# Shared tiles split in the first GEGLU sample, LoRA products in fp32r passes, one linear layer moved to the tail

**Profiler page.** The page is one execution under the profiler, slowest core; times in us unless marked ns, Lnnn a source line. Parts: engine busy times, 40 slices in busy tenths (PEclk is TensorE's granted clock), DMA queues, the critical chain, the costliest instruction groups (busy, mean ns, idle before and its releaser), DMA issues.

```text
span 994.8 us, 12836 instructions
## 1 busy us (share of the span) xinstructions
PE 977.3 (98%) x4304; PEld 803.5 (81%) x4304; DVE 580.7 (58%) x819; ACT 447.6 (45%) x702; POOL 0.2 (0%) x4
## 2 busy tenths in 40 slices
PE   6999999999999999999999999999999999999997
PEld 5878778777888888888788888887888888888885
DVE  6787887665555545554555564555454555564554
ACT  3555655443444444444444444444344434443442
POOL 0000000000000000000000000000000000000000
PEclk9999999999999999999999999999999999999999
DMA  8532322111112211122111212111211121112000
GB/s 328 214 115 76 127 95 96 64 64 64 64 64 75 74 64 64 58 86 70 52 67 64 66 67 80 64 64 67 85 64 64 64 85 64 64 64 84 33 1 22
DMA packets 17429, 78.29 MB, mean 79 GB/s; under 512 B 3408, under 2 KB 3664, under 8 KB 17360
## 3 DMA queue, kind: packets, MB, share of 16 engines
q1 hardware_dynamic: 16928, 77.41, 22.2%
q10 hardware_dynamic: 432, 0.01, 0.0%
HBM read 73.23 MB, written 4.19 MB: 78 GB/s over the span
## 4 chain that ended last, share of the span: by engine, by line
PE 94%; DVE 3%; ACT 1%; issue 1%; DMA 0%; DVEq 0%; SPq 0%; ACTq 0%
PE ps_first L313 10%; PE ps_out L313 10%; PE ps_first L315 10%; PE ps_first L314 10%; PE ps_out L315 10%; PE ps_out L314 10%; PE ps_second L314 10%; PE ps_second L315 10%; PE ps_second L313 10%; PE ps_mix L313 1%; PE ps_mix L315 1%; PE ps_mix L314 1%; PE ps_mix L390 1%; DMA raw<-mix_w_in 0%; ACT hidden_hi L538 0%
## 5 line engine op out<-in xcount | busy, mean ns | idle before, releaser
L538 ACT ACTIVATE hidden_hi<-hidden 128x512 fp32r<-128x512 f32 x224 | 141.6, 632 | 339.3 <-DVE hidden L694 203.8
L621 DVE TENSOR_TENSOR hidden_lo<-hidden,hidden_hi 128x512 fp32r<-128x512 f32 x224 | 155.1, 693 | 156.5 <-ACT hidden_hi L538 156.5
L694 DVE SCALAR_TENSOR_TENSOR hidden<-ps_second,top_w,gated 128x512 f32<-128x512 f32 x128 | 96.1, 751 | 167.7 <-PE ps_second L315 161.9
L529 ACT ACTIVATE gated<-ps_first 128x512 f32<-128x512 f32 x192 | 114.9, 598 | 168.4 <-PE ps_first L315 168.4
L621 DVE TENSOR_TENSOR ring_lo<-raw,ring_hi 128x768 fp32r<-128x768 f32 x160 | 153.2, 957 | 6.1 <-ACT ring_hi L502 0.3
L502 ACT ACTIVATE ring_hi<-raw 128x768 fp32r<-128x768 f32 x160 | 133.1, 832 | 0.0
L313 PE MATMUL ps_first<-xs_hi,ring_hi 128*128 128x512 f32 x320 | 125.1, 391 | 3.2 <-DVE xs_lo L621 1.8
L313 PE MATMUL ps_out<-hidden_hi,ring_hi 128*128 128x512 f32 x320 | 124.8, 390 | 1.5 <-DVE x L675 1.5
L314 PE MATMUL ps_first<-xs_lo,ring_hi 128*128 128x512 f32 x320 | 124.6, 389 | 0.0
L315 PE MATMUL ps_first<-xs_hi,ring_lo 128*128 128x512 f32 x320 | 124.6, 389 | 0.0
L315 PE MATMUL ps_out<-hidden_hi,ring_lo 128*128 128x512 f32 x320 | 124.5, 389 | 0.0
(11 more groups left out here) (74 smaller groups left out, 1215.0 us busy)
## 6 DMA issues: line engine op xcount, KB each, us to landing
raw<-geglu_w_in SPq DMA_DIRECT2D x64, 768.0 KB, 4.3
raw<-swiglu_w_in SPq DMA_DIRECT2D x16, 768.0 KB, 4.4
out<-x SPq DMA_DIRECT2D x7, 512.0 KB, 2.9
raw<-shared_w_in SPq DMA_DIRECT2D x4, 768.0 KB, 4.5
x<-x_in SPq DMA_DIRECT2D x1, 2560.0 KB, 13.1
raw<-mix_w_in SPq DMA_DIRECT2D x4, 512.0 KB, 6.3
x<-x_in SPq DMA_DIRECT2D x3, 512.0 KB, 10.0
out<-x SPq DMA_DIRECT2D x2, 256.0 KB, 2.0
```

What stands on the lines that cost most here:

```text
L529: act.activation(gated[:, j % 2, :], ps_first[:, j % 2, :], ACT.Gelu_apprx_tanh)\
L538: act.activation(hidden_hi[:, j % 2, :], hidden[:, j % 2, :], ACT.Copy).then_inc(hid_hi_done, 1)
L621: return dve.tensor_tensor(out_lo, whole, hi.bitcast(F32), ALU.subtract)
L694: last = dve.scalar_tensor_tensor(out=to, in0=second, scalar=top_w[:, b, k:k + 1], in1=gate, op0=ALU.mult, op1=ALU.mult)
```

**Old kernel.**

| what | value |
|---|---|
| median of 3 runs | 996.93 us |
| the profiled execution's time / its span | 996.62 us / 994.8 us |
| PE busy | 977.3 us (98%), granted clock 1.0 throughout |
| DVE / ACT busy | 580.7 us (58%) / 447.6 us (45%) |
| share of PE in the chain that ended last | 94% |
| from one fp32r matmul of 512 columns to the next | 0.23 us |
| PE waiting for the output additions of SWIGLU | 1.5 us, 4 times |
| DMA between 25 and 37 us, the busiest stretch | 371 GB/s |
| DVE busy from 150 to 200, and 200 to 250 us (first GEGLU sample) | 34.9 of 50, 28.5 of 50 us |

**Reference program.**

```python
x = x + linear(x, w_bot) + bias              # w_bot: per sample, sum over g of cond * weight[g] * mask
e = argmax(cond)                             # per sample: one expert of 8, H = 512
x = x + (silu(x @ Wu[e].T + bu[e]) * (x @ Wg[e].T + bg[e])) @ Wd[e].T + bd[e]
w, sel = top_k(softmax(cond), 2)             # per sample: two experts of 8, I = 1024, and a shared one
x = x + sum_k w[k] * geglu(x, sel[k]) + geglu(x, shared)
x = x + x @ W_base.T + b_base + 2 * lora     # lora: sum over e of cond[e] * (x @ A[e].T) @ B[e].T
```

**Modification.** Four things are changed. The loads and splits of shared chunks 1 to 3 move from the SWIGLU loop into the first GEGLU sample, where each shared tile is split two tiles ahead, and PE waits for each one alone. The LoRA products, plain fp32 matmuls before, become three fp32r passes each, on operands that ACT and DVE split first. The last linear layer of sample 6 leaves the middle of sample 7: one half is computed ahead of the last down product, the other behind it, with buffers of its own (wm_last for weights, the idle half of xs for sample 7's input). The store of sample 6 moves behind all loads.

```diff
@@ SyncE
             with sp.Fori(1, BATCH // 2) as pair:
                 load_swiglu(2 * pair, 0)
                 load_swiglu(2 * pair + 1, 1)
-                load_shared(pair)
...
                         sp.dma_start(raw_chunk[:, n % RAW_SLOTS, :], geglu_w_in[e, q])\
                           .then_inc(raw_landed[n % RAW_SLOTS], 16)
-                        if n == 5 and not is_at(b, 0):
+                        if is_at(b, 0) and n % 2 == 1 and n < 7:
+                            load_shared((n + 1) // 2)
+                        if n == 5 and not is_at(b, 0) and not is_at(b, LAST):
                             store(b - 1)
...
             load_geglu(0)
-            with sp.Fori(1, BATCH) as b:
+            with sp.Fori(1, LAST) as b:
                 load_geglu(b)
+            load_geglu(LAST)
+            store(LAST - 1)
@@ TensorE
                 if is_shared(layer, j):
-                    if is_at(b, 0) and j == 2:
-                        pe.wait_ge(shared_lo_done, GEGLU_TILES)
+                    if is_at(b, 0):
+                        pe.wait_ge(shared_lo_done, j // 3 + 1)
...
             def lora_pair(pair):
-                if pair == 0:
-                    pe.wait_ge(lora_landed, 16 * 3)
-                pe.wait_ge(lora_scaled, pair + 1)
+                pe.wait_ge(lora_lo_done, pair + 2)
...
-                    last = pe.matmul(ps_mix[:, c, :], lora_a[:, c * P:(c + 1) * P],
-                                     lora_b_scaled.rearrange("p c d -> p (c d)"), start=True, stop=True)
+                    columns = slice(c * P, (c + 1) * P)
+                    last = three_passes(ps_mix[:, c, :], lora_a_hi[:, columns], lora_a_lo[:, columns],
+                                        wm_hi[:, :, :].rearrange("p c d -> p (c d)"),
+                                        wm_lo[:, :, :].rearrange("p c d -> p (c d)"), start=True, stop=True)
...
-                    if layer == GEGLU and j == 4 and not is_at(b, 0):
+                    if layer == GEGLU and j == 4 and not is_at(b, 0) and not is_at(b, LAST):
                         mixed_linear(1, b - 1)
...
+                    if layer == GEGLU and is_at(b, LAST) and j == TILES[GEGLU] - 1:
+                        mixed_half(1, LAST - 1, 0)
                     down_product(layer, b, j)
...
+            mixed_half(1, LAST - 1, 1)
             mixed_linear(1, LAST)
@@ ScalarE and VectorE, in walk (both alike)
                     coming = ahead(layer, b, parity, j, 2)
                     if coming and not is_shared(coming[0], coming[3]):
                         split_weights(*coming)
-                    if layer == SWIGLU and parity == 1 and j >= 2:
-                        split_shared(pair, j - 2)
+                    elif coming and is_at(coming[1], 0):
+                        split_shared(coming[3] // 3)
...
+                    if layer == GEGLU and is_at(b, 0) and j % 3 == 1 and j // 3 < LORA_PAIRS:
+                        split_lora(j // 3)
@@ VectorE
-                        if not is_at(b, 0) and j == 5:
+                        if not is_at(b, 0) and not is_at(b, LAST) and j == 5:
                             add_mix(1, b - 1)
...
+            add_mix_half(1, LAST - 1, 0)
             add_out(GEGLU, LAST)
             split_mix_x(1, LAST)
+            add_mix_half(1, LAST - 1, 1)
             add_mix(1, LAST)
```

More of the change, by code:

```diff
@@ L123, in for_samples @@
 def for_samples(engine, step):
-    step(0, 0, 0)
+    step(0, 0)
     with engine.Fori(0, (BATCH - 2) // 2) as i:
-        step(2 * i + 1, 1, i)
-        step(2 * i + 2, 0, i)
-    step(LAST, LAST % 2, (BATCH - 2) // 2)
+        step(2 * i + 1, 1)
+        step(2 * i + 2, 0)
+    step(LAST, LAST % 2)
 def build(nc, x_in, cond_in, mixer_parts_in, mix_w_in, mask_in, mix_bias_in, swiglu_w_in,
@@ L162, in build @@
         wm_lo = sb("wm_lo", [P, CT, DIM], F32R)
+        wm_last_hi = sb("wm_last_hi", [P, CT, DIM], F32R)
+        wm_last_lo = sb("wm_last_lo", [P, CT, DIM], F32R)
         gated = sb("gated", [P, 2, TOKENS])
@@ L171, in build @@
         lora_a = sb("lora_a", [P, DIM])
+        lora_a_hi, lora_a_lo = xm_hi[:, 0, 0:DIM], xm_lo[:, 0, 0:DIM]
         lora_b = sb("lora_b", [P, DIM])
@@ L212, in build @@
         lora_scaled = sem("lora_scaled")
+        lora_hi_done, lora_lo_done = map(sem, ("lora_hi_done", "lora_lo_done"))
         lora_made = sem("lora_made")
@@ L362, in down_product, with mixed_half @@
                 last.then_inc(down_done, 1)
+            def mixed_half(layer, b, m):
+                n = sample_no(layer, b)
+                if layer == GEGLU and is_at(b, LAST):
+                    w_hi, w_lo = wm_last_hi, wm_last_lo
+                    x_hi, x_lo = xs_hi[:, 1 - LAST % 2], xs_lo[:, 1 - LAST % 2]
+                else:
+                    w_hi, w_lo = wm_hi, wm_lo
+                    x_hi, x_lo = xm_hi, xm_lo
+                pe.wait_ge(wm_lo_done, CT * n + m + 1)
+                wait(pe, mix_added, CT * n + m + 1 - CT)
+                for c in range(CT):
+                    if m == 0:
+                        pe.wait_ge(xm_lo_done, CT * n + c + 1)
+                    last = three_passes(ps_mix[:, m, :], w_hi[:, c, m * P:(m + 1) * P],
+                                        w_lo[:, c, m * P:(m + 1) * P], x_hi[:, c, :], x_lo[:, c, :],
+                                        start=c == 0, stop=c == CT - 1)
+                last.then_inc(mix_done, 1)
             def mixed_linear(layer, b):
-                n = sample_no(layer, b)
                 for m in range(CT):
[L369 to L378, removed]
+                    mixed_half(layer, b, m)
             def lora_pair(pair):
-                if pair == 0:
-                    pe.wait_ge(lora_landed, 16 * 3)
-                pe.wait_ge(lora_scaled, pair + 1)
+                pe.wait_ge(lora_lo_done, pair + 2)
                 pe.wait_ge(mix_added, CT * BATCH)
@@ L423, in walk @@
                         lora_pair(j // 3)
+                    if layer == GEGLU and is_at(b, LAST) and j == TILES[GEGLU] - 1:
+                        mixed_half(1, LAST - 1, 0)
                     down_product(layer, b, j)
-            for_samples(pe, lambda b, parity, pair: walk(SWIGLU, b, parity))
-            for_samples(pe, lambda b, parity, pair: walk(GEGLU, b, parity))
+            for_samples(pe, lambda b, parity: walk(SWIGLU, b, parity))
+            for_samples(pe, lambda b, parity: walk(GEGLU, b, parity))
+            mixed_half(1, LAST - 1, 1)
             mixed_linear(1, LAST)
@@ L436, in _ @@
             input_sample = act.alloc_register("input_sample")
-            shared_pair = act.alloc_register("shared_pair")
             act.wait_ge(route, 2 * BATCH + 1)
@@ L455, in split_mix_w @@
                 n = sample_no(layer, b)
-                wait(act, mix_done, CT * n)
+                to = wm_hi
+                if layer == GEGLU and is_at(b, LAST):
+                    to = wm_last_hi
+                else:
+                    wait(act, mix_done, CT * n)
                 if layer == 1 and is_at(b, 0):
@@ L460, in split_mix_w @@
                 at = sample_register(b)
-                act.activation(wm_hi[:, :, :], own_w[:, :, at, :], ACT.Copy).then_inc(wm_hi_done, CT)
+                act.activation(to[:, :, :], own_w[:, :, at, :], ACT.Copy).then_inc(wm_hi_done, CT)
             def split_mix_x(layer, b):
@@ L467, in split_mix_x @@
                     act.wait_ge(x_landed[b if isinstance(b, int) and b < 3 else 3], 16)
-                wait(act, mix_done, CT * n)
+                to = xm_hi
+                if layer == GEGLU and is_at(b, LAST):
+                    to = xs_hi[:, 1 - LAST % 2]
+                else:
+                    wait(act, mix_done, CT * n)
                 for c in range(CT):
@@ L474, in split_mix_x @@
                     at = sample_register(b)
-                    act.activation(xm_hi[:, c, :], x[:, at, c, :], ACT.Copy).then_inc(xm_hi_done, 1)
+                    act.activation(to[:, c, :], x[:, at, c, :], ACT.Copy).then_inc(xm_hi_done, 1)
             def split_input(layer, b, parity):
@@ L503, in split_weights, with split_shared @@
                    .then_inc(ring_hi_done, 1)
[L505 to L513, removed]
+            def split_shared(t):
+                act.wait_ge(shared_landed, 16 * (t // CHUNK + 1))
+                tile = slice(t % CHUNK * TILE_W, (t % CHUNK + 1) * TILE_W)
+                act.activation(shared_hi[:, t // CHUNK, tile], raw_chunk[:, RAW_SLOTS, tile], ACT.Copy)\
                    .then_inc(shared_hi_done, 1)
@@ L538, in split_hidden, with split_lora, walk @@
                 act.activation(hidden_hi[:, j % 2, :], hidden[:, j % 2, :], ACT.Copy).then_inc(hid_hi_done, 1)
-            def walk(layer, b, parity, pair):
+            def split_lora(pair):
+                if pair == 0:
+                    act.wait_ge(lora_landed, 16 * 3)
+                    act.wait_ge(mix_done, CT * BATCH)
```

(45 more changed lines are left out.)

**Outcome.** The edit cost 0.56% of the run time.

The changed kernel takes 1002.84 us (median of 4 runs, 1001.24 to 1004.7), the kernel before 997.0 us beside it: ratio 1.0056, 95% interval 1.0045 to 1.0068. The change makes it slower by about 5.8 us. The profiled execution took 1001.24 us; its span is 999.4 us, 4.6 us more than before.

The account below looks back on a forecast made before the run. PE was taken to bound the kernel, busy 98% of the span. Late chunks +8.6, LoRA -2.1, tail -2.0 and SWIGLU loop -1.2 gave +3.3 us, 1000.3 us, range 995.0 to 1005.5.

Parts of the forecast that it names:

- late expert chunks behind blocked loads of the shared expert: First GEGLU sample: SyncE issues in order, so shared loads waiting for splits delay expert chunks; predicted cost +8.6 us.
- three waits of PE: First GEGLU sample: PE waits for late chunks, 3.3 us lost twice, about 2.0 us the third time without LoRA ahead.
- From the split's end to the landing: Loads behind the shared split: one lands in 4.3 us, the second in line about 2.2 us later.
- LoRA in three passes: LoRA pairs: PE held 1.88 us each, six fp32r passes need about 1.36 us; four pairs give back 2.1 us.
- The moved linear layer: Last sample and tail: twelve matmuls, 2.7 us, leave the last sample; net -2.0 us after gap and store costs.
- a gap that they overfill: Tail: the layer's first half overfills the 0.81 us gap ahead of the last down product by some 0.3 us.
- the store of sample 6: Tail: this 512 KB store, 2.9 us, runs just ahead of the last two stores, costing about 0.4 us.
- The SWIGLU loop without the shared splits: SWIGLU loop: DVE without shared splits ends 1.5 us of PE waits on output additions, about -1.2 us.
- three gains: Whole kernel: predicted savings of 2.1 us from LoRA, 2.0 us from the tail and 1.2 us from the SWIGLU loop.

**Why the prediction was right.**

The prediction said slower, 1000.3 us (995.0 to 1005.5). Measured were 1002.84 us against 997.0. Its main reason, late expert chunks behind blocked loads of the shared expert, is the cause. That the number came within 2.6 us is in part luck: a cost that it left out and a gain that it put too low stand against each other, as the terms below show.

**Main cause: the order in which SyncE issues loads.** The change put each shared load, which first waits until two shared tiles are split, into SyncE's queue ahead of an expert chunk that is wanted one tile later. Predicted were three waits of PE, 3.3, 3.3 and 2.0 us; the trace of the changed kernel has 2.7, 4.2 and 1.9 us, 8.8 in sum against 8.6, with one too long and one too short. In its chain of waits, the shared tile's split ends at 190.4 us, 5.9 us after PE's products of the tile as predicted; the two loads are issued at 190.45 and 190.97, the chunk lands at 196.4, and PE, idle since 195.6, starts again at 198.3. With the shared loads asked for two chunks later, and every split where the change put it, the kernel took 990.61 us: 12.2 us less than changed, 6.5 less than before. With the shared move alone, and LoRA and the last linear layers as before, it took 1005.6 us. From the split's end to the landing the prediction had 6.5 us. It was 6.0 the first time (190.43 to 196.41) and 7.4 the second (220.73 to 228.16): there an expert number is read between the two loads, which puts the chunk's issue 0.6 us later, and the chunk itself took 6.3 us to land and not 5.4, for which the runs show no reason.

**The term that was missing: the half clock.** The prediction counted the waits but not what PE's idleness does to the passes behind. From 228.0 to 234.8 us the granted clock was 0.5, falling when PE had been without a matmul for 2.1 us of the second wait, and 512-column passes came 0.43 us apart, not 0.23. That is 2.2 us more for the passes behind the wait. With extra matmuls that kept PE busy through the waits the clock stayed at 1.0 and the kernel took 999.73 us, 3.1 us less, with six runs 1.5 us apart where the changed kernel's four are 3.5 us apart. Starting PE again was not counted either: the first pass behind each wait takes 0.50 us and not 0.23, 0.8 us for the three. The Trainium skill, "TensorE: Matmul & The Clock Gate", Part 1, has two states of the clock, 1.2 and 2.4 GHz, set by how busy PE has been; the 0.43 us agree with its 426.7 ns for 512 columns at the lower one.

**LoRA in three passes: 2.1 us predicted, about 1.6 us measured.** With the SWIGLU and shared parts as before, the time from the first LoRA addition to the last fell from 42.6 us (189.8 to 232.4) to 41.4 us (190.0 to 231.4) for three pairs, 0.41 us a pair. The 1.88 us taken for the four fp32 records of a pair run on over the start of the next product, whose first record starts 1.3 us after theirs in the kernel before (187.84 and 189.16), so they overstate what a pair held PE.

**The moved linear layer: -2.0 us predicted, about -2.4 us measured.** The prediction took twelve passes out of the last sample, less 0.3 us for a gap that they overfill and 0.4 us for the store of sample 6. The stretch of samples 1 to 7 is 2.6 us shorter, the tail 0.2 us longer (11.1 against 10.9 us). Both halves go into gaps as foreseen. The 0.4 us for the store, issued 1.2 us ahead of the last two, and the 0.3 us for the gap are together not there in full; no run tells them apart.

**The SWIGLU loop without the shared splits: -1.2 us predicted, about -3 us measured.** The stretch up to the first LoRA addition is 3.3 us shorter, of which 0.4 us is the first pair. The predicted size was read from PE's waits alone, 1.5 us. With the shared move alone the same stretch is 3.0 us shorter. Each of the four waits also made PE start again, with a first pass of 0.47 us in place of 0.23: that is 1.0 us more. The last 0.4 us were not traced.

In the profiled execution: -0.4 (start) - 3.3 + 10.7 - 2.6 + 0.2 = +4.6 us. The 10.7 us are those of the rest of sample 0: 8.8 us of waits, about 2.2 us of half clock, 0.8 us of first passes, less 1.2 us of LoRA, which comes to 10.6. Against the prediction's terms, the half clock and the first passes are 3.0 us that it left out, and the SWIGLU loop is 1.7 us that it put too low.

Put together, the change was three gains, 6.5 us with the order mended, and one misplaced kind of queue entry of 12.2 us. The prediction had 5.3 us for the three gains. With LoRA and the moved linear layer alone the kernel took 994.8 us, a gain of 2.3 us where these two terms say 4.0: two waits of 0.3 and 0.7 us for the output addition appear at the turns of the sample loop, which with their first passes make about 1.5 us. Its trace shows ACT 3.9 us without work and without a releaser ahead of them; the reason for that is open.

**What to carry to other kernels.**

In this kernel's load queue every wait was passed on to what stood behind it: 12.2 us for three loads. Before a load with a wait of its own is put into such a queue, look up when its wait ends and when the next entry is wanted; moving it two entries later cost nothing here. Price a wait of TensorE as the wait, plus the start of the first pass, plus, where it is long, a stretch at half clock (2.2 us behind 4.2 us of waiting here); and when the profile shows short waits that a change will end, count the restarts with them.

**What the runs showed of the hardware.**

- The granted clock fell to 0.5 around an idle stretch of PE of 4.2 us and stayed there for 6.8 us; around idle stretches of 2.7 and 1.9 us in the same execution it did not fall. When it falls is not fixed to the idle stretch: here it was 2.1 us into it, with the shared move alone 0.5 us after PE had started again from 4.3 us of idleness, and then it lasted 3.4 us.
- A gap of only 0.3 us costs PE 0.24 us more than its length: the first pass behind it takes 0.47 to 0.50 us, where passes stand 0.23 us apart. The 0.50 us stayed where extra matmuls filled the gap.
- With a shared load and two expert chunks of 768 KB issued together, the first chunk landed 6.0, 7.4 and 6.3 us after the first issue, at up to 418 GB/s; the median of the 64 chunks is 4.3 us from their own issue.
